# TensorE's order of steps in the attention, written out per pair of heads

## The diff under test

TensorE's order is now a string of letters for each pair: M is the next ring item, E the next exponential tile, V the next batch of values. A batch holds several tiles, old pair and new pair in turn; there are three in a pair (two or three slots each), seven in the last pair. The row transposes of a pair are followed by two more ring items before that pair's first E. Ahead of the first E stand 10 ring items instead of 11. In the last pair the two first head sums move ahead of it, and the other sums move to other tiles. The guard for rows with no live key (three small operations in `row_parts`) goes; the row copy, a `tensor_copy`, becomes a `tensor_scalar` that multiplies by 2^28 and by 2^-28. The first line of the changed file's imports gets `zip_longest`.

```diff
     "PT": DA_AT, "X": H_AT, "den": H_AT + 4096,
-    "half": HC_AT, "nmax": HC_AT + 128, "allm": HC_AT + 192, "mrest": HC_AT + 256,
+    "half": HC_AT, "nmax": HC_AT + 128, "mrest": HC_AT + 256,
     "mcols": DUT_AT + 12832,
     "sel": OWN_BASE + 20064, "wo": OWN_BASE + 512, "w": OWN_BASE + 4608, "ug": OWN_BASE + 12800, "c0_row": OWN_BASE + 18944,
     "bias": OWN_BASE + 19968, "gb": OWN_BASE + 20000, "c0": OWN_BASE + 20032, "uo": HS_AT, "bo": BM_AT,
@@ -1022,7 +1023,7 @@
         PB = 12
         PT = here("PT", [P, PB, HP, CH])
         NM = HP * LT
-        half, nmax, allm = here("half", [P, 2, NM, 2]), here("nmax", [P, NM]), here("allm", [P, NM])
+        half, nmax = here("half", [P, 2, NM, 2]), here("nmax", [P, NM])
         mrest, mcols = here("mrest", [P, NM]), here("mcols", [P, NM, P])
         X, den = here("X", [P, G, CH]), here("den", [P, G, CH])
 
@@ -1093,11 +1094,11 @@
         heads_sum = [pA[0][:, g % 2, 0:CH] for g in range(G)]
         o_ps = [pA[1][:, t, 0:D] for t in range(LT)]
         UA = 2 * NM
+        ROW_STEPS, INF_AT = 5, 2.0 ** 28
         ROW_AT = [0] + [3] * (U - 2) + [0]
         RING = U * (UA + 1)
-        RING_EARLY = UA + 3
-        RING_OVER, RING_LAST = KT * (U - 2) + 6, 4
-        PV_FIRST, PV_LAST = KT // 2, KT - KT // 2
+        RING_EARLY = UA + 2
+        X_LAST = 9
 
         V_GAP = (3, 4, 10)
         LATE_AFTER = {0: [13]}
@@ -1135,30 +1136,21 @@
                 return u, None
             return u + 1, i - (i > ROW_AT[u])
 
-        def values_at(u, t):
-
-            tiles = []
-            if u < U - 1:
-                if t in PV_AT:
-                    c = PV_AT.index(t)
-                    if u:
-                        tiles.append((u - 1, PV_FIRST + c))
-                    if c:
-                        tiles.append((u, c - 1))
-                return tiles
-            if t < PV_LAST:
-                tiles.append((u - 1, PV_FIRST + t))
-            if t >= 3:
-                tiles.append((u, t - 3))
-            if t == KT - 1:
-                tiles += [(u, KT - 3), (u, KT - 2), (u, KT - 1)]
-            return tiles
-
-        PV_AT = (1, 3, 5, 7, 9, 11, 12)
+        def batch(u, b):
+
+            old, new = (PV_LAST if u == U - 1 else PV_MID)[b]
+            old, new = [(u - 1, i) for i in old if u], [(u, i) for i in new]
+            return [x for both in zip_longest(old, new) for x in both if x]
+
+        PV_MID = (((7, 8), (0, 1)), ((9, 10), (2, 3, 4)), ((11, 12), (5, 6)))
+        PV_LAST = (((7, 8, 9), (0, 1)), ((10, 11, 12), (2, 3, 4)), ((), (5, 6)), ((), (7, 8)), ((), (9, 10)),
+                   ((), (11,)), ((), (12,)))
+        STEPS = ["MMMMMMMMMMEMEEMEEMEMEEMVMMVMEMEVMEMEEM"] + ["EMEEMEEMVMEMEEEMVMEMEEEMV"] * (U - 3) + [
+            "EMEEEMEMVEMEEEVEEEMEV", "EEEEEVEEEVEEEVVEEVVV"]
         pv_rank, pv_count = {}, 0
         for u in range(U):
-            for t in range(KT):
-                for tile in values_at(u, t):
+            for b in range(STEPS[u].count("V")):
+                for tile in batch(u, b):
                     pv_count += 1
                     pv_rank[tile] = pv_count
         pt_slot, pt_after, held = {}, {}, [0] * PB
@@ -1176,22 +1168,16 @@
 
         def row_parts(eng, u):
 
-            at, new = 8 * u, nmax[:]
+            at, new = ROW_STEPS * u, nmax[:]
             eng.wait_ge(s["m_step"], at + 1)
-            eng.tensor_scalar(allm[:], new, MASKED / 2, 3e38, ALU.is_gt, ALU.mult).then_inc(s["m_step"], 1)
-            eng.wait_ge(s["m_step"], at + 2)
-            eng.tensor_tensor(allm[:], allm[:], allm[:], ALU.mult).then_inc(s["m_step"], 1)
-            eng.wait_ge(s["m_step"], at + 3)
-            eng.tensor_tensor(new, new, allm[:], ALU.add).then_inc(s["m_step"], 1)
-            eng.wait_ge(s["m_step"], at + 4)
             if u:
                 eng.wait_ge(s["a_done"], row_at(u - 1) + 1)
             eng.tensor_copy(mcols[:, :, MAX0:MAX0 + 1].bitcast(BF16)[:, :, 1], new).then_inc(s["m_step"], 1)
-            eng.wait_ge(s["m_step"], at + 5)
+            eng.wait_ge(s["m_step"], at + 2)
             eng.tensor_tensor(mrest[:], new, mcols[:, :, MAX0], ALU.subtract).then_inc(s["m_step"], 1)
-            eng.wait_ge(s["m_step"], at + 6)
+            eng.wait_ge(s["m_step"], at + 3)
             eng.tensor_copy(mcols[:, :, MAX0 + 1:MAX0 + 2].bitcast(BF16)[:, :, 1], mrest[:]).then_inc(s["m_step"], 1)
-            eng.wait_ge(s["m_step"], at + 7)
+            eng.wait_ge(s["m_step"], at + 4)
             eng.tensor_tensor(mcols[:, :, MAX0 + 2], mrest[:], mcols[:, :, MAX0 + 1], ALU.subtract).then_inc(
                 s["m_step"], 1)
 
@@ -1361,7 +1347,7 @@
                             s["p_done"], 1)
                         if t == 1 and u > 1:
                             x_from_psum(u - 2)
-                        if t == PV_LAST + 1 and u == U - 1:
+                        if t == X_LAST and u == U - 1:
                             x_from_psum(u - 1)
                 x_from_psum(U - 1)
                 act.activation(rt[:, 1:2], keep["ident"][:, 0:1], ACT.Sqrt)
@@ -1543,7 +1529,7 @@
 
                 def max_rows(k, u):
 
-                    pe.wait_ge(s["m_step"], 8 * (u + 1))
+                    pe.wait_ge(s["m_step"], ROW_STEPS * (u + 1))
                     for i in range(NM):
                         mm = pe.transpose(pA[k % 2][:, 0, i * P:(i + 1) * P], mcols[:, i, :], keep["ident"][:])
                     mm.then_inc(s["a_done"], 1)
@@ -1608,36 +1594,40 @@
                                        skip_group_check=True)
                     mm.then_inc(s["pv_done"], 1)
 
-                def ring_target(j):
-
-                    if j >= RING_OVER + RING_LAST:
-                        return RING
-                    return min(RING - 1, RING_EARLY + 1 + (j + 1) * (RING - 1 - RING_EARLY) // RING_OVER)
+                def last_sums(t):
+
+                    if t == 1:
+                        pe.wait_ge(keep["ffn_loaded"], 16 * FFN_LOADS)
+                        pe.wait_ge(s["a_max"], RING)
+                        for qt in range(LT):
+                            pe.matmul(o_ps[qt], keep["ident"][:], x1[:, qt, :], start=True, stop=False,
+                                      skip_group_check=True)
+                    if t == 6:
+                        head_sum(2)
+                    if t in (5, 8, 11):
+                        out_proj((t - 5) // 3)
 
                 def run(masked):
                     k = RING_EARLY
-                    for j in range(KT * U):
-                        u, t = j // KT, j % KT
-                        exp_unit(u, t, masked)
-                        while k < ring_target(j):
-                            ring(k, masked)
-                            k += 1
-                        for tile in values_at(u, t):
-                            values(*tile)
-                        if u == U - 1:
-                            if t == 0:
-                                pe.wait_ge(s["a_max"], RING)
-                                head_sum(0)
-                                head_sum(1)
-                            if t == 2:
-                                pe.wait_ge(keep["ffn_loaded"], 16 * FFN_LOADS)
-                                for qt in range(LT):
-                                    pe.matmul(o_ps[qt], keep["ident"][:], x1[:, qt, :], start=True, stop=False,
-                                              skip_group_check=True)
-                            if t == 4:
-                                head_sum(2)
-                            if t in (5, 7, 9):
-                                out_proj((t - 5) // 2)
+                    for u in range(U):
+                        t = b = 0
+                        for step in STEPS[u][0 if u else RING_EARLY:]:
+                            if step == "M":
+                                ring(k, masked)
+                                k += 1
+                            elif step == "E":
+                                exp_unit(u, t, masked)
+                                if u == U - 1:
+                                    last_sums(t)
+                                t += 1
+                            else:
+                                for tile in batch(u, b):
+                                    values(*tile)
+                                b += 1
+                        if u == U - 2:
+                            pe.wait_ge(s["a_max"], RING - 1)
+                            head_sum(0)
+                            head_sum(1)
                     assert k == RING, k
                     head_sum(G - 1)
                     out_proj(G - 1)
@@ -1790,15 +1780,15 @@
 
                     buf = half[:, u % 2]
                     if u:
-                        dve.wait_ge(s["m_step"], 8 * u)
+                        dve.wait_ge(s["m_step"], ROW_STEPS * u)
                     dve.wait_ge(s["a_max"], max_at(u, UA - 1) + 1)
```

(5 more changed lines are left out.)

## What the kernel has to compute

```python
Q = (query @ W_q.T).reshape(b, q_len, 16, 16).transpose(0, 2, 1, 3)   # K, V alike
scores = jnp.einsum('bhqd,bhkd->bhqk', Q, K) * scale
scores = scores + bias                                  # slope of the head x distance
scores = jnp.where(mask[:, None, :, :] == 0, -jnp.inf, scores)
m = jnp.max(scores, axis=-1, keepdims=True)
e = jnp.exp(scores - m)
attn = e / (1.0 + jnp.sum(e, axis=-1, keepdims=True))
out = jnp.einsum('bhqk,bhkd->bhqd', attn, V)
```

## Baseline

| what | value |
|---|---|
| time, median of 3 runs | 461.61 us (461.21 to 461.66) |
| profiled execution's own time | 461.33 us |
| its span on the slowest core | 459.5 us |
| TensorE, VectorE, ScalarE busy over the span | 89%, 79%, 71% |
| the same in the stretch 390 to 400 us | 9.69, 7.65, 7.03 of 10 us |
| reductions of the maxima begin | 325.33 us |
| row transposes of the last pair; last copy of values to `X` begins | 414.24; 434.79 us |
| granted TensorE clock, 330 to 340; 350 to 430; 440 to 450 us | 0.69; 1.00; 0.68 |

### Its profile

One profiled execution on the slowest core, in us unless ns is written; L12 is line 12 of the kernel. 1 busy time (PEld: TensorE's weight loads), 2 busy tenths in 40 slices (PEclk: granted clock), 3 DMA queues, 4 the chain that ended last, 5 costly groups with the idle time before them and its releaser, 6 DMA issues.

```text
span 459.5 us, 7214 instructions; the slowest of 8 cores (454.6 to 459.5 us)
## 1 busy us (share of the span) xinstructions
PE 409.9 (89%) x2709; PEld 244.4 (53%) x2709; DVE 364.8 (79%) x410; ACT 325.8 (71%) x475; POOL 174.2 (38%) x139
## 2 busy tenths in 40 slices
PE   5999989656599999999999999999789999999884
PEld 3544334235566666665666666588444444444353
DVE  2795999966898999999999999983677777768133
ACT  2569999689897979797979889603336666675533
POOL 0010098753785366666666666800001111120000
PEclk9999989877599999999999999999979999999978
DMA  7493300713140000101010100994799400000000
GB/s 182 116 278 119 85 0 0 103 36 73 33 122 1 2 23 25 47 1 47 0 49 1 47 1 19 188 149 78 146 130 166 127 1 1 0 3 1 0 1 26
DMA packets 22672, 27.93 MB, mean 61 GB/s; under 512 B 7858, under 2 KB 18099, under 8 KB 22228
## 3 DMA queue, kind: packets, MB, share of 16 engines
q1 hardware_dynamic: 21292, 26.47, 26.3%
q0 software_dynamic: 144, 0.82, 1.1%
q10 hardware_dynamic: 1200, 0.14, 0.2%
HBM read 23.31 MB, written 4.12 MB: 60 GB/s over the span
## 4 chain that ended last, share of the span: by engine, by line
PE 45%; DVE 22%; issue 16%; ACT 7%; POOL 5%; DMA 4%; SPq 0%; DVEq 0%; POOLq 0%; ACTq 0%
PE tiled_ps L1474 8%; DVE weighted L1748 7%; PE pv_ps L1606 6%; PE exp_ps L1572 5%; PE sum_ps L1491 4%; PE in_ps L299 4%; PE max_ps L1538 4%; PE out_ps L1512 3%; DVE h L1771 3%; DVE half L1786 2%; DMA scratch_kd<-kpart 1%; DVE conv_even L750 1%; PE h_ps L1505 1%; DMA w_in<-in_WinT 1%; PE gate_ps L1661 1%
## 5 line engine op out<-in xcount | busy, mean ns | idle before, releaser
L1748 DVE TENSOR_TENSOR weighted<-tiled_ps,duT 128x1024 f32<-128x1024 f32 x112 | 129.9, 1209 | 7.1 <-PE tiled_ps L1474 6.9
L1474 PEld LDWEIGHTS tiled_ps<-ident,decay 128*128 128x128 f32 x888 | 97.3, 142 | 47.4 <-ACT decay L1319 32.8
L1319 ACT ACTIVATE decay<-S,A 128x896 f32<-128x896 f32 x120 | 114.4, 1032 | 2.1 <-DVE duT L858 2.1
L1474 PE MATMUL tiled_ps<-ident,decay 128*128 128x128 f32 x888 | 111.4, 278 | 0.3 <-DVE duT L858 0.3
L1360 ACT ACTIVATE PT<-exp_ps 128x512 f32<-128x512 f32 (+1 forms) x104 | 59.7, 596 | 38.4 <-PE exp_ps L1572 38.0
L1786 DVE TENSOR_REDUCE half<-max_ps 128x1 f32<-128x802 f32 x64 | 61.5, 989 | 18.1 <-PE max_ps L1538 17.0
L1491 PE MATMUL sum_ps<-weighted,Bm 128*2 128x512 f32 x448 | 58.3, 592 | 4.4 <-DVE weighted L1748 4.4
L1404 POOL TENSOR_TENSOR hC<-h,C_spread 128x512 f32<-128x512 f32 x26 | 30.9, 1188 | 56.9 <-DVE h L1771 56.9
L1771 DVE TENSOR_TENSOR_SCAN h<-dA,dBu 128x514 f32<-128x514 f32 x32 | 44.4, 1388 | 1.0
L1181 POOL TENSOR_SCALAR allm<-nmax 128x4 f32<-128x4 f32 x7 | 1.6, 233 | 101.6 <-DVE nmax L1795 101.6
L1606 PE MATMUL pv_ps<-PT,V 128*32 128x256 f32 (+1 forms) x416 | 40.0, 391 | 0.0
(11 more groups left out here) (199 smaller groups left out, 580.0 us busy)
## 6 DMA issues: line engine op xcount, KB each, us to landing
Kg<-scratch_kd SPq DMA_DIRECT2D x24, 200.1 KB
scratch_kd<-kpart SPq DMA_DIRECT2D x6, 384.0 KB, 5.6
B_spread<-scratch_bcd SPq DMA_DIRECT2D x8, 256.0 KB, 3.7
xT<-in_xT_before SPq DMA_DIRECT2D x4, 451.0 KB, 8.4
C_spread<-scratch_bcd SPq DMA_DIRECT2D x7, 256.0 KB, 3.4
mask_first<-in_mask SPq DMA_DIRECT2D x1, 1601.0 KB, 11.8
ctx<-in_ctxT SPq DMA_DIRECT2D x3, 512.0 KB, 10.7
pos_all<-in_kpos SPq DMA_DIRECT2D x1, 800.5 KB, 8.9
```

The costliest lines, as they stand in the source:

```text
L1319: act.activation(E[:, q % EB, d, :], S[:, d, p * SW:(p + 1) * SW], ACT.Exp, scale=A[:, d, n:n + 1]).then_inc(s["exp_done"], 1)
L1474: mm = pe.transpose(tiled[p % TB][:, j, d * P:(d + 1) * P], E[:, (SPANS * n + b * SPANS // NB) % EB, d, at:at + P], keep["ident"][:])
L1748: dve.tensor_tensor(W[:, p % WB], tiled[p % TB][:], duT[:, 2 * i:2 * i + 2, :], ALU.mult).then_inc(s["mult_done"], 1)
```

## Forecast, written ahead of the run

TensorE was taken to bound the middle of the attention, 11.0 us a pair; 3.0 us from six pairs, 1.1 around the first and 2.5 in the last make 6.6 off 461.6, so 455.0 us, range 451.5 to 459.0.

## On the chip

New time over old: 0.976, so faster.

The changed kernel takes 450.28 us (median of four runs) against 461.41 us beside it: the ratio is 0.976, interval 0.9737 to 0.9782, or 11.1 us less. One of the four took 462.62 us, with a lower granted clock on two of the cores (0.90), and stays out of the ratio. Forecast were 455.0 us, 451.5 to 459.0.

What follows compares the result with a forecast made beforehand.

Steps and rivals of the forecast that it cites:

- the two prices: Middle pairs, TensorE: each value visit saved returns 0.11 us behind it, perhaps 0.1 more inside; 0.4 to 0.8 a pair.
- Its 0.47 a slot: Values in a row on TensorE: 1.88 / 4 = 0.47 us a slot, against 0.57 for a slot standing alone.
- bursts in which ScalarE and VectorE fall behind: Middle pairs: score steps in bursts outrun ScalarE and maxima outrun VectorE, giving back 0.2 to 0.3 us a pair.
- The strongest case for slower: Long batches starve VectorE's two and ScalarE's three buffers; TensorE waits about 1 us a burst: 463.5 us; slower 0.06.
- the wait ahead of the row transposes: Some pairs: shorter GpSimd chain and earlier transposes remove the 0.3 us that TensorE waits ahead of the transposes.
- its net 0.5: Pairs after the first and before the last: 0.5 us net gain each, x 6 pairs = 3.0 us.
- summed steps to 11.0 us: Middle of the attention: TensorE's steps for a pair sum to 11.0 us, the whole period between successive row transposes.
- the forecast's other terms: A middle pair on TensorE: 13 score steps 2.9 us, seven value slots 4.0, and 7 x 0.11 behind them.
- The first pair's three VectorE operations: Ahead of the first pair: VectorE does three small guard operations less, 0.6 us on the path.
- The first two pairs: First pair, bound by VectorE with about 1 us of gaps, may gain 0.5 us; the next counts among the six at 0.5.
- The last pair was forecast at 2.5: Last pair: 13 visits to four groups 1.0 us, 14 slots instead of 16 0.9, steadier slots maybe 0.6.
- The last four value tiles: End of the last pair: the final four value tiles stay exposed as before.

## Review

### Why the direction was right and the size too small

**The main cause.** The kernel got 11.1 us faster (461.41 to 450.28), and 10.9 of it lie in the attention, from the first reduction of maxima to the last copy of values. The larger part is TensorE's order: it goes to the values three times a pair instead of seven, which is worth 0.9 to 1.0 us a pair. The smaller part is the shorter chain of small operations that TensorE waits for ahead of the row transposes: 0.58 us a pair. The shares, by stages in us; a pair is measured by ScalarE's copy of a finished pair out of PSUM, which occurs once a pair, and the whole attention has the first two pairs too:

| kernel | five middle pairs | last pair | whole attention |
|---|---|---|---|
| before | 56.74 | 15.41 | 109.29 |
| before, rows' chain shortened alone | 54.11 | 15.41 | 105.74 |
| after, guard operations put back | 52.30 | 13.45 | 103.33 |
| after | 49.34 | 13.46 | 98.43 |

The shorter chain alone brought 3.55 us, and the new order on top of it 7.3. The other way round the new order brought 6.0, and the shorter chain on top of it 4.9. Part of that difference comes from the first two pairs, whose time varies by 1.2 to 1.7 us between the cores of one run; without them the chain has 3.2 or 3.6 and the order 6.7 or 6.4.

**A step that was mis-sized: what a visit costs.** A visit is one uninterrupted run of values on TensorE, and a slot of it one tile or two side by side. The forecast saw the two prices, 0.11 us behind each visit and some 0.1 inside it, and left open whether the second is saved for slots of two tiles. It is, and it is larger: batches of two and three slots take 1.00 and 1.43 us, a single slot 0.57, so a slot is 0.43 and a visit 0.14 + 0.11 = 0.25. Four visits less are 1.0 us a pair, where the forecast had 0.4 to 0.8. Its 0.47 a slot came from four slots in a row at 1.88 us, divided by four; those are 4 x 0.43 and one visit's 0.14. With seven visits put back into the middle pairs of the kernel after, a pair took 11.36 us instead of 9.94, 0.55 of it a wait that their new place brought in, and 0.87 the visits (1.04, less 0.16 of waits for ScalarE that the long batches had brought; the 0.55 is read from the trace and taken off). The Trainium skill, TensorEngine Tiling (Array Packing), section Key Properties, says that changing the tiling mode drains TensorE; that fits the 0.14 and 0.11 at the change between 32-column values and the 128-column steps. The type changes there too (float32 and bfloat16), but it is not what costs: a single slot behind a float32 projection over 128 columns takes 0.57 as well, four matmuls of that projection take 1.06 behind a visit and 0.86 behind a bfloat16 tile, and an exponential tile behind them takes 0.22, as in an unbroken stream. What a visit adds behind it is about the next step's first load of weights, which in the timeline starts only as the visit ends: 0.11 where a load takes 0.10, 0.15 for the row transposes (0.14) and 0.20 for the projection (0.19). What the 0.14 inside consists of stays open.

**What was given back.** The forecast took off 0.2 to 0.3 us a pair for bursts in which ScalarE and VectorE fall behind. The trace of the kernel after shows 0.16: three exponential tiles 0.74 instead of 0.66, two 0.52 instead of 0.44. Of matmuls waiting for VectorE its list of waits has 0.2 us in all between 345 and 404 us. The strongest case for slower, a wait of about 1 us at each burst, did not happen.

**The step that failed: the wait ahead of the row transposes.** The forecast named it, 0.3 us in some pairs, but gave it no figure a pair: with 0.6 for visits (the middle of its range) and 0.25 given back, its net 0.5 leaves 0.15 for it. The trace of the kernel before has it in each of the four pairs from 363 to 408 us, 0.65, 0.32, 0.31 and 0.32, mean 0.40, and the transposes behind it take 0.19 longer. With the chain shortened alone, in the old order, a middle pair took 10.87 us instead of 11.45: 0.58. With the guard operations put back into the kernel after it was 0.57 again, of which the trace shows 0.38 as TensorE's wait for GpSimd and 0.19 as slower transposes behind that wait (0.63 against 0.44). The second part was taken in the forecast for the transposes' own duration, as its sum has them at 0.63.

**The base was read in one place.** The forecast summed steps to 11.0 us and found them equal to one interval between transposes. The old order computed 9.3 ring items a pair there (a ring item is one unit of maxima, or the row transposes of a pair), so the transposes came closer together than the pairs, and a middle pair took 11.45. The sum had accounted for all of a period that was not the pair's. With 8.3 maxima at 0.34, the transposes at 0.44 and the forecast's other terms it is 10.9, which is what a pair took with the chain shortened alone (10.87), and the waits of 0.40 and the 0.19 behind them make it 11.45. Together a middle pair fell by 1.48 us: 1.0 for visits, less 0.16 of new waits, plus 0.58 for the chain, and about 0.1 (an estimate, 0.3 items at 0.34) for the items that no longer run ahead. The forecast had 0.5. Over the five middle pairs 7.4 us came off where it had 2.5. That difference, 4.9, is more than the whole miss (455.0 against 450.3); the last pair gave 0.55 less than forecast. Some 0.4 us a pair of it is the price of visits and some 0.4 the wait, about equal parts.

**The edges.** The first pair's three VectorE operations were forecast at 0.6 us and measured 0.60 (9.24 to 8.64 us). The first two pairs gained 0.9 by the median, with a spread between cores of 1.2 to 1.7; the forecast had 0.5 for each of them, and how the gain is shared between the two stays open. The last pair was forecast at 2.5 and measured 1.95, from behind its second exponential tile, so that two of the 13 visits of before and, in both kernels, the two first head sums (1.06 us before, 0.97 after) stand ahead of that stretch. A cost that the forecast did not look for stands in it: TensorE waits 0.83 us for VectorE, which has the last row copy, two bias steps of 1.8 each, a reciprocal of 1.8 and a product to do before the first projection. With 13 visits put back in the last pair the attention grew by 1.9 us, and not by the 3.1 of nine visits and two slots; the filled wait accounts for 0.8 of the difference, and 0.4 stays open. The last four value tiles stayed at 1.88 us, as forecast.

**The lead.** The new order also takes the row transposes earlier. With the guard back, moving the row transposes one ring item later cost 0.12 us in a middle pair (10.54 to 10.66) and 1.1 in the pair before the last, where they then waited 1.22: 1.6 over the five middle pairs. Its worth without the guard wasn't measured.

### What to carry to other kernels

When two kinds of matmul alternate on a full TensorE, time a short and a long run of each kind and solve for the price of the change; here 0.25 us a visit on slots of 0.43. Before a sum of busy steps is called the whole period, measure the period by a mark that occurs once per unit of work, over several units: what the sum lacks is waits. A short chain on an idle engine is on the path as soon as the full engine arrives ahead of its end, and the matmuls behind the wait cost more as well.

### What the runs showed of the hardware

- A visit of 32-column float32 matmuls between bfloat16 steps costs TensorE 0.14 us inside and 0.11 behind it, whether it holds one, two or three slots: 0.57, 1.00, 1.43. The part behind it follows the next step's first load of weights: 0.11 with loads of 0.10 us, 0.15 with 0.14, 0.20 with 0.19 (1.06 instead of 0.86 for four float32 matmuls of 128 columns).
- Two tiles of values in different column groups take the time of one: 8 instructions 0.57, 4 instructions 0.56; over two slots 16 take 1.00 and 8 take 0.99. The Trainium skill, TensorEngine Tiling (Array Packing), section Key Properties, says that different tiles can load and multiply in parallel, and by these four numbers this trace agrees.
- Four row transposes take 0.44 us in an unbroken stream and 0.63 after a wait of 0.3 to 1.2.
- Seven GpSimd operations of 0.20 to 0.24 us on 4 columns, each waiting for the last, took 2.27 us from the start of the VectorE operation that releases them (0.16) to the transposes behind them: 0.04 to 0.08 us lies between two of them.
- The granted clock of TensorE fell to 0.50, its lower level of 1.2 GHz, around the first row transposes, where TensorE had waited for VectorE's first reductions (2.46 us in one piece ahead of the transposes of the kernel after). On seven cores of that run it was low for about 6.8 us and on core 4 for about 3.4 (estimates from its mean over short stretches, such as 0.58 and 0.57 in the two of 2 us from 332 to 336 us), and the first two pairs took 27.0 and 25.8 us.
